# Adjacency turned once, expert chains in banks of their own, and a new order

## The diff under test

ScalarE copies each batch's turned adjacency out of PSUM in the convolution stage into an SBUF tile for all 8 batches; both layers multiply by that tile, and the second loading and turning go. The expert chains of batches 2 and 3 get banks of their own (the two of t_maxima), and the last batch's sums and gates go to a bank of t_scores. The first four degrees use a bank of t_maxima. The lists of all engines in the last stage are reordered.

```diff
+            def keep_adj(b):
+                act.wait_ge(s["adj_psum"], b + 1)
+                act.activation(c["adjT"][:, b, :], p_adj[:, :], ACT.Copy).then_inc(s["adj_kept"], 1)
...
             def weigh(b, q):
-                dve.wait_ge(s["adj_psum"], b + 1)
+                dve.wait_ge(s["adj_kept"], b + 1)
                 dve.wait_ge(s["expo_ready"], (b + 1) * J)
-                dve.tensor_tensor(aT[:, q, :, :], expo[:, q, :, :], p_adj[:, :].rearrange("p (j n) -> p j n", j=J),
+                dve.tensor_tensor(aT[:, q, :, :], expo[:, q, :, :], c["adjT"][:, b, :].rearrange("p (j n) -> p j n", j=J),
...
+    CHAIN_BANKS = (p_f[:, :], p_f[:, :], p_m[:, 0, :], p_m[:, 1, :])
+    EARLY_DEGREES = 4
...
+    def low(b):
+        return CHAIN_BANKS[b][:, 0:N]
+    def high(b):
+        return CHAIN_BANKS[b][:, N:2 * N]
+    def sums_bank(b):
+        return p_t[:, 0, :] if b == B_OWN - 1 else p_a[:, :]
+    def degree_bank(i):
+        return p_m[:, 0, :] if i < EARLY_DEGREES else p_f[:, :]
...
-        for i in range(B):
-            after(sp, s["adj_psum"], i - 1)
-            sp.dma_start(adj[:, i % 2, :, :], d["adj"][batch(i)].rearrange("(j p) m -> p j m", p=P))\
-              .then_inc(adj_loaded[i % 2], 16)
...
-        def turn_adj(i):
-            pe.wait_ge(adj_loaded[i % 2], 16 * (i // 2 + 1))
-            for m in range(J):
-                for j in range(J):
-                    last = pe.transpose(p_adj[:, m * N + j * P:m * N + (j + 1) * P],
-                                        adj[:, i % 2, j, m * P:(m + 1) * P], ident[:, :])
-            last.then_inc(s["adj_psum"], 1)
...
         def weight_sums(b):
+            pe.wait_ge(s["weighed"], (b + 1) * 6)
...
         def second_layer(b):
-            pe.matmul(f0, w_fc[:, 1, :], fc1n[:, :], start=False, stop=True, skip_group_check=True)\
+            pe.matmul(low(b), w_fc[:, 1, :], fc1n[:, :], start=False, stop=True, skip_group_check=True)\
...
         # the end of TensorE's list
+        weight_sums(3)
+        pe.wait_ge(s["fx_ready"], 2)
+        turn_layers(0)
         pe.wait_ge(s["out_ready"], 7)
         values(3, 1)
-        pe.wait_ge(s["gateT_ready"], 3)
+        pe.wait_ge(s["u2_var"], 1)
         first_layer(1)
         widen_gates(2)
         gates(3)
         pe.wait_ge(s["fc1_ready"], 2)
+        turn_fout(0)
         second_layer(1)
-        weight_sums(3)
+        turn_sums_gates(3)
+        mix(2)
...
         mix(3)
+        turn_mix(3)
+        turn_fout(1)
         pe.wait_ge(s["fc1_ready"], 3)
-        turn_mix(3)
         second_layer(2)
-        pe.wait_ge(s["fc2_ready"], 3)
         final_gates(1)
...
             dve.tensor_tensor(weights[:, i % SLOTS, two, :], att[:, i % 2, two, :],
-                              p_adj.rearrange("p (o n) -> p o n", o=1).broadcast_to([P, 2, J * N]), ALU.mult)\
+                              c["adjT"][:, batch(i):batch(i) + 1, :].broadcast_to([P, 2, J * N]), ALU.mult)\
```

More of the change, by code:

```diff
@@ L625, in turn_adj @@
             def turn_adj(b, q):
-                after(pe, s["aT_ready"], b)
+                after(pe, s["adj_kept"], b)
                 pe.wait_ge(adj_loaded[q], 16 * (b // 2 + 1))
@@ L1250, in degrees @@
             for j in range(J):
-                last = pe.transpose(f1[:, j * P:(j + 1) * P], degT[:, i % 2, j * P:(j + 1) * P], ident[:, :])
+                last = pe.transpose(degree_bank(i)[:, N + j * P:N + (j + 1) * P], degT[:, i % 2, j * P:(j + 1) * P], ident[:, :])
             last.then_inc(s["degree_psum"], 1)
@@ L1366, in weight_sums @@
                     for h in range(H):
-                        last = pe.matmul(a0[rows(h), to * P:(to + 1) * P], to_row[:, e, :],
+                        last = pe.matmul(sums_bank(b)[rows(h), to * P:(to + 1) * P], to_row[:, e, :],
                                          weights[:, (b * 3 + n) % (2 * SLOTS), h, e * P:(e + 1) * P],
@@ L1375, in gates @@
             for e in range(E):
-                last = pe.matmul(a1[rows(e), :], w_gate[:, e, :], outT[:, b % 2, :, e, :], start=True, stop=True,
+                last = pe.matmul(sums_bank(b)[rows(e), N:2 * N], w_gate[:, e, :], outT[:, b % 2, :, e, :], start=True, stop=True,
                                  tile_position=(0, e * HD), skip_group_check=True)
@@ L1390, in turn_gate_weights @@
             for j in range(J):
-                last = pe.transpose(f1[0:H * E, j * P:(j + 1) * P], flat(g_scaled[:, j * H:(j + 1) * H, :]),
+                last = pe.transpose(high(b)[0:H * E, j * P:(j + 1) * P], flat(g_scaled[:, j * H:(j + 1) * H, :]),
                                     ident[:, :])
@@ L1412, in turn_mix @@
             for j in range(J):
-                last = pe.transpose(f1[:, j * P:(j + 1) * P], mixT[:, j * P:(j + 1) * P], ident[:, :])
+                last = pe.transpose(high(b)[:, j * P:(j + 1) * P], mixT[:, j * P:(j + 1) * P], ident[:, :])
             last.then_inc(s["u_psum"], 1)
@@ L1418, in turn_fx @@
             for j in range(J):
-                last = pe.transpose(f0[:, j * P:(j + 1) * P], flat(unit[:, j * H:(j + 1) * H, :]), ident[:, :])
+                last = pe.transpose(low(b)[:, j * P:(j + 1) * P], flat(unit[:, j * H:(j + 1) * H, :]), ident[:, :])
             last.then_inc(s["fx_psum"], 1)
@@ L1435, in mix_layers @@
             pe.wait_ge(s["fc2_ready"], b + 1)
-            pe.matmul(f1, centre[:, :], fxT[:, :], start=True, stop=False, skip_group_check=True)
-            pe.matmul(f1, centre[:, :], fc2m[:, :], start=False, stop=True, skip_group_check=True)\
+            pe.matmul(high(b), centre[:, :], fxT[:, :], start=True, stop=False, skip_group_check=True)
+            pe.matmul(high(b), centre[:, :], fc2m[:, :], start=False, stop=True, skip_group_check=True)\
               .then_inc(s["mix2_psum"], 1)
@@ L1442, in turn_layers @@
             for j in range(J):
-                last = pe.transpose(f0[:, j * P:(j + 1) * P], mix2T[:, j * P:(j + 1) * P], ident[:, :])
+                last = pe.transpose(low(b)[:, j * P:(j + 1) * P], mix2T[:, j * P:(j + 1) * P], ident[:, :])
             last.then_inc(s["u2_psum"], 1)
@@ L1448, in turn_fout @@
             for j in range(J):
-                last = pe.transpose(f1[:, j * P:(j + 1) * P], flat(unit2[:, j * H:(j + 1) * H, :]), ident[:, :])
+                last = pe.transpose(high(b)[:, j * P:(j + 1) * P], flat(unit2[:, j * H:(j + 1) * H, :]), ident[:, :])
             last.then_inc(s["fo_psum"], 1)
@@ L1499, in tensor @@
         turn_result(0)
-        pe.wait_ge(s["ah_ready"], 6)
-        turn_adj(3)
+        degrees(1)
+        pe.wait_ge(s["lin_ready"], 3)
+        turn_x(4)
+        degree_rows(2)
+        project_qk(4)
+        project_lin(3)
+        turn_x(5)
+        pe.wait_ge(s["att_ready"], 8)
+        score(4)
+        project_qk(5)
         pe.wait_ge(s["degree_ready"], 2)
-        degree_rows(2)
-        project_lin(3)
+        degrees(2)
         pe.wait_ge(s["y_ready"], 1)
         result(1)
[L1507 to L1514, removed]
         pe.wait_ge(s["degree_ready"], 3)
@@ L1556, in tensor @@
+        project_lin(6)
+        pe.wait_ge(s["xT_ready"], 8)
+        degree_rows(5)
+        pe.wait_ge(s["kv_ready"], 1)
+        turn_result(3)
+        pe.wait_ge(s["q_ready"], 1)
+        project_qk(7)
+        pe.wait_ge(s["degT_ready"], 6)
+        degree_rows(6)
+        pe.wait_ge(s["qk_ready"], 8)
+        maxima(0, 0, 0)
+        pe.wait_ge(s["lin_ready"], 7)
+        degrees(5)
         pe.wait_ge(s["att_ready"], 14)
         score(7)
-        pe.wait_ge(s["ah_ready"], 14)
-        queries(0)
@@ L1578, in tensor @@
[L1578 to L1584, removed]
+        pe.wait_ge(s["top_ready"], 1)
+        maxima(0, 0, 1)
+        pe.wait_ge(s["degT_ready"], 7)
+        pe.wait_ge(s["degree_ready"], 6)
+        turn_ex(1)
+        pe.wait_ge(s["y_ready"], 4)
+        result(4)
         pe.wait_ge(s["top_ready"], 2)
         maxima(0, 1, 0)
-        pe.wait_ge(s["y_ready"], 6)
@@ L1588, in tensor @@
-        result(6)
-        pe.wait_ge(s["sx_ready"], 2)
-        degrees(7)
+        pe.wait_ge(s["exT_ready"], 2)
+        degrees(6)
+        turn_result(4)
+        result(5)
+        pe.wait_ge(s["degree_ready"], 7)
+        project_lin(7)
         pe.wait_ge(s["top_ready"], 3)
         maxima(0, 1, 1)
-        pe.wait_ge(s["yT_ready"], 7)
-        keys_values(1)
+        pe.wait_ge(s["lin_ready"], 8)
+        degree_rows(7)
+        pe.wait_ge(s["y_ready"], 5)
+        turn_result(5)
+        pe.wait_ge(s["degT_ready"], 8)
@@ L1595, in tensor @@
+        multiply_sx(1)
         turn_ex(2)
@@ L1597, in tensor @@
         maxima(0, 2, 0)
+        pe.wait_ge(s["sx_ready"], 2)
+        degrees(7)
+        pe.wait_ge(s["y_ready"], 6)
+        keys_values(1)
         pe.wait_ge(s["degree_ready"], 8)
-        project_lin(7)
+        multiply_sx(2)
         pe.wait_ge(s["top_ready"], 5)
         maxima(0, 2, 1)
-        pe.wait_ge(s["lin_ready"], 8)
-        multiply_sx(2)
+        turn_ex(3)
```

(264 more changed lines are left out.)

406 lines of the change are left out of this document (159 added, 247 removed).

## What the kernel has to compute

```python
x = x + L0_gnn(layernorm(x), adj)     # convolution, distances, A = exp(-dist) * adj, GRU
x = x + L0_ffn(layernorm(x))          # 30 recurrent steps
x = x + L1_gnn(layernorm(x), adj)     # sigmoid attention times adj, degrees, layer norm
x = x + L1_ffn(layernorm(x))          # 4 heads x 4 experts
...
# third layer
att = sigmoid(einsum('bhxd,bhyd->bhxy', q, k) * scale)
adj_h = adj[:, None] * att
deg = sum(adj_h, -1);  dis = where(deg > 0, deg ** -0.5, 0)
Y = einsum('bhxy,bhyd->bhxd', dis[..., :, None] * adj_h * dis[..., None, :], X)
...
# fourth layer
att = softmax(einsum('bnesd,bntd->bnest', q, k) * d ** 0.5 + causal)
out = einsum('bnest,bntd->bnesd', att, v)
gs = softmax(out @ gate_w + gate_b)              # over the experts
mixed = einsum('bnsed,bnse->bnsd', out, gs)
hn = layernorm(mixed + resid)
hx = layernorm(relu(hn @ fc1 + b1) @ fc2 + b2 + hn)
result = hx * softmax(hx @ fgate)
```

## Baseline

| | us |
|---|---|
| time, median of 3 | 660.3 |
| time of the profiled execution | 660.78 |
| its span on the slowest core | 658.8 |
| TensorE busy, 480 to 500 us | 18.81 of 20 |
| TensorE busy, 520 to 540 us | 19.98 of 20 |
| TensorE busy, 540 to 560 us | 19.98 of 20 |
| TensorE busy, 580 to 600 us | 18.28 of 20 |
| TensorE busy, 620 to 640 us | 11.26 of 20 |
| TensorE busy, 640 to 659 us | 6.97 of 19 |
| ScalarE busy, 80 to 120 us | 11.85 of 40 |

### Its profile

The page is one execution under the profiler, slowest core; times in us unless marked ns, Lnnn a source line. Parts: engine busy times, 40 slices in busy tenths (PEclk is TensorE's granted clock), DMA queues, the critical chain, the costliest instruction groups (busy, mean ns, idle before and its releaser), DMA issues. The chain is left out here.

```text
span 658.8 us, 13569 instructions; the slowest of 8 cores (648.8 to 658.8 us)
## 1 busy us (share of the span) xinstructions
PE 598.4 (91%) x4646; PEld 426.1 (65%) x4646; DVE 467.5 (71%) x1531; ACT 374.8 (57%) x1019; POOL 349.8 (53%) x607
## 2 busy tenths in 40 slices
PE   2799999998899999999999999959998899999653
PEld 1688888886577777777777777746665465565422
DVE  3554555449799999999999999954779645752333
ACT  1122222234588889888888898817673665432111
POOL 2371111114699999999999999941666400020221
PEclk9999999998999999999999999978999699998665
DMA  7120001000000000000000000010100000000000
GB/s 205 34 61 17 1 1 33 1 1 0 1 1 1 1 1 1 2 1 1 2 1 2 1 1 1 1 48 19 48 18 1 2 2 1 3 2 9 0 8 17
DMA packets 11192, 9.16 MB, mean 14 GB/s; under 512 B 3061, under 2 KB 10614, under 8 KB 11126
## 3 DMA queue, kind: packets, MB, share of 16 engines
q1 hardware_dynamic: 10624, 8.29, 4.5%
q10 hardware_dynamic: 502, 0.02, 0.0%
HBM read 7.77 MB, written 0.52 MB: 13 GB/s over the span
## 5 line engine op out<-in xcount | busy, mean ns | idle before, releaser
L866 POOL TENSOR_TENSOR r_scale<-r_spread,minus_half 128x2 f32<-128x2 f32 x240 | 169.6, 707 | 30.9 <-DVE r_spread L986 18.8
L60 DVE BATCH_NORM_STATS2 r_bn<-r_h 128x6 f32<-128x256 f32 x240 | 103.4, 431 | 7.8 <-ACT r_h L929 2.4
L929 ACT ACTIVATE r_h<-r_h 128x256 f32<-128x256 f32 x240 | 98.3, 410 | 0.0
L872 POOL TENSOR_SCALAR r_h<-r_h,r_scale 128x128 f32<-128x128 f32 x210 | 79.2, 377 | 0.0
L968 DVE TENSOR_SCALAR r_h<-r_h,r_scale 128x128 f32<-128x128 f32 x240 | 73.6, 307 | 1.6 <-POOL r_scale L866 1.6
L909 PE MATMUL c_gate<-ffn_w,r_hT 128*128 128x128 f32 x384 | 68.3, 300 | 0.0
L909 PEld LDWEIGHTS c_gate<-ffn_w,r_hT 128*128 128x128 f32 x384 | 50.0, 190 | 11.5
L986 DVE TENSOR_SCALAR r_spread<-r_bn 128x2 f32<-128x2 f32 x240 | 52.2, 218 | 0.1
L83 POOL TENSOR_TENSOR rstd<-var,minus_half 128x2 f32<-128x2 f32 x24 | 17.5, 732 | 55.8 <-DVE var L77 55.8
L2594 POOL TENSOR_TENSOR t_u_rstd<-t_u_var,minus_half 128x8 f32<-128x8 f32 x4 | 6.6, 1642 | 71.2 <-DVE t_u_var L2308 71.2
L925 ACT ACTIVATE r_t<-c_gate 128x256 f32<-128x256 f32 x92 | 35.4, 384 | 11.0 <-PE c_gate L909 3.9
(11 more groups left out here) (354 smaller groups left out, 1513.4 us busy)
## 6 DMA issues: line engine op xcount, KB each, us to landing
g_adj<-in_adj SPq DMA_DIRECT2D x8, 256.0 KB, 3.3
t_adj<-in_adj SPq DMA_DIRECT2D x8, 256.0 KB, 2.6
x<-in_x SPq DMA_DIRECT2D x8, 128.0 KB, 6.1
g_w<-in_conv SPq DMA_DIRECT2D x1, 576.0 KB, 11.2
g_w<-in_conv SPq DMA_DIRECT2D x1, 512.0 KB, 10.3
out<-x SPq DMA_DIRECT2D x4, 128.0 KB, 1.8
g_w<-in_wih SPq DMA_DIRECT2D x1, 384.0 KB, 11.8
w_late<-in_w_late SPq DMA_DIRECT2D x1, 322.0 KB
```

The lines of the kernel that those rows point to most:

```text
L60: return dve.bn_stats(six, two_tiles.rearrange("p t d -> p d t"))
L866: pool.tensor_tensor(scale[:, g, :], spread[:, g, :], c["minus_half"][:, 0:TG], ALU.pow)\
L872: pool.tensor_scalar(h[:, g, a, :], h[:, g, a, :], scale[:, g, a:a + 1], 1.0, ALU.mult, ALU.mult)\
L929: act.activation(h[:, g, :, :], h[:, g, :, :], ACT.Silu).then_inc(silu_done, 1)
```

## On the chip

New time over old: 0.970, so faster.

The kernel with the change takes 640.7 us (median of 4 runs, 640.15 to 643.11) against 661.65 us for the kernel before in the same comparison: a ratio of 0.970, 95% interval 0.966 to 0.975. The gain by the ratio is 20 us; the prediction was a gain of 11.8 us, from 660.3 to 648.5 us. Where an execution in the chip's slower state is among those of a kernel, as the one of 672.6 us among the four of before here, it counts in the medians of this document and not in the ratios. The profile of the kernel after is of the execution that took 643.1 us.

The account below looks back on a forecast made before the run. TensorE was taken to bound the kernel from 441 to 600 us, then chains of small dependent steps; 2.6 + 5.4 + 4.5 = 12.5 us of gain, less 0.7 for new waits, gave 648.5 us, 8 in 10 between 641 and 658.

Parts of the forecast that it names:

- the end of the kernel is a chain of small steps: After TensorE's busy stretch (441 to 600 us), until 655 us, chains of small, dependent steps were claimed to set the end.
- the forecast 12.5 us: Whole kernel: the summed gain, 2.6 + 5.4 + 4.5 us, before 0.7 us was left for new waits.
- 8.0 were for the adjacency: Attention stage: 2.6 us from its earlier start and 5.4 us from the dropped transposes.
- 4.5 for the end: Kernel's end: batches 2 and 3 no longer share one bank, 3.5 us at two handoffs, 4.5 with smaller waits.
- the adjacency's load: Attention stage's start: TensorE stands for this load; without it x can be turned some 2.6 us sooner, TensorE's queue following.
- the 5.4 us of transposes: Attention stage: 32 transposes of the adjacency on TensorE go, 5.4 us, on the path because TensorE hardly idles there.
- the sharing of the bank: Last chains: batches 2 and 3 wait for each other in one bank; separate banks save 4.5 us, smaller waits included.
- two handoffs of the last chain: Kernel's end: fc1n (638.2) to second layer (640.14), fc2m (642.1) to next product (643.72); 3.5 us claimed for bank sharing.
- waits that the new order brings: Reordered lists of the last stage: 0.7 us allowed against the gain, giving 648.5 us.
- the last sums' new place: Kernel's end: last weight sums, 3.9 us of TensorE, ahead of the last values; part of the case for 664 us.
- the way to end slower: End and busy stretch: some 8 us of new waits in each, 664 us; slower by over 2% had chance 0.05.
- eight more reads of PSUM: Convolution stage: added on ScalarE, claimed to cost nothing, since ScalarE idles two thirds of it and TensorE never waits.

## Looking back

### Why the prediction was right in direction and too small

The main cause of the measured outcome: the steps of the last expert batches were interleaved anew at the end of the engines' lists, which banks of their own allow. With the banks and only that tail of the order, and nothing else of the change, the kernel took 645.2 us against 661.4, 16 of the some 20 us; the banks without it took 660.9 us against 661.1. From the product that gates the last batch's experts to the last store of x the cores' median fell from 53.5 to 34.7 us by that. The other 4.5 us, 645.2 to 640.7 us, came from the new order ahead of the tail together with the kept adjacency; this is a difference between two comparisons whose intervals overlap a little (0.973 to 0.978 and 0.966 to 0.975), so its size is rough.

The direction was right, and that the end of the kernel is a chain of small steps which the change shortens was right too. That 640.7 us lies as near to the 648.5 us as it does owes something to luck: of the forecast 12.5 us, 8.0 were for the adjacency, which brought nothing by itself, and 4.5 for the end, which brought 16, so two errors of opposite sign were added.

- The prediction said that the adjacency's load holds up the stage's start by 2.6 us, on the path. The load did hold it up: x is now turned 1.1 us after VectorE starts on it, where it was 4.3, so 3.2 us sooner. But that shift didn't reach the end by itself. With the adjacency kept alone the kernel took 662.5 us, not less than 661.1.
- It said that the 5.4 us of transposes are on the path because TensorE is busy almost without a gap. This step failed. A busy TensorE was not the bound: the transposes filled places in TensorE's list where it would have waited for the degrees on VectorE, and without them it waits there, 2.0 us in one place. On two cores with the same share of lower clock, up to the last gates product, TensorE was busy for 3.6 us less and idle for 3.8 us more with the adjacency kept. The kept adjacency cost 1.5 us in the old order, 1.9 with the banks and 3.5 with the new tail. With the new order ahead of the tail the kernel took 8.0 us less than without it; how much of that this order would give without the kept adjacency was not tried.
- It put the sharing of the bank at 4.5 us, by two handoffs of the last chain. Both handoffs went, from 1.96 and 1.58 us to 0.14 and 0.06, but the term was mis-sized: from the last gates product to the end the cores' median fell from 53.5 to 33.9 us, and on the slowest cores from 53.6 to 37.8. Half of it lies ahead of the stretch that was read: on the slowest cores the last gates product to the last product of the mix took 25.2 us before and 17.5 after, mainly because the weight sums no longer stand between the gates and their copy (5.2 us) and because eight matmuls no longer run at the lower clock behind 3.86 us of idle TensorE (3.78 us before, 2.02 after). The rest of the chain took 28.4 and 20.3. And the prediction took the bank for the cause of the two handoffs. What stood between was TensorE's list: two steps of batch 2, for which TensorE waited 3.19 and 1.20 us, and with banks of their own in the old order it waited the same 3.19 and 1.20 us.
- It left 0.7 us for waits that the new order brings, and gave a loss by the last sums' new place as the way to end slower. The runs show no loss: with the last sums put back, in place and bank, the kernel took 643.3 us, 2.5 more, by intervals that overlap. In their new place they delay the last gates by 1.6 us, and the tail behind the gates is shorter, by 4.9 us in the median of the cores and by 1.0 on the slowest.
- It said that eight more reads of PSUM in the convolution stage cost nothing. The runs leave that open: the attention stage starts between 435.1 and 438.0 us on the cores before, between 436.8 and 440.9 after, and between 435.9 and 440.0 in the kernel with the banks and the tail, which doesn't have these reads. By the cores' medians the five kernels with the reads start it at 438.0 to 438.9 us and the three without at 437.2 to 437.9, so a cost of up to some 1 us isn't excluded.

### What to carry to other kernels

Where engines run fixed lists, a freed resource is worth only what the lists are rewritten to use: test the resource in the old order, and the order by itself where that is possible. Work on a busy engine may be filler for a wait; before its time is put in a sum, ask what the instruction behind it waits for. What looks like a wait for a bank may be a step of another chain that stands between in the list. In a tail of dependent chains, measure from the last step that all chains share to the end, not a few handoffs of the last chain, and put work that nothing waits for (here the sums) before, not between, two steps that a chain needs together. Where the cores of one execution fall in two groups by their clock, compare cores of the same group, not medians.

### What the runs showed of the hardware

The same program with the same gap gets another clock on different cores. In the kernel before TensorE has a gap of some 2 us between 508 and 518 us on every core; behind it the granted clock stays at full speed on five cores and falls to half on cores 2, 6 and 7. Stretches of 5 us, first core 4, which keeps its clock, then core 6 of before:

```profile
510.00:515.00 5.00, 3.10 (x52) 1.70 (x48) 3.99 (x13) 4.67 (x7) 3.93 (x6) 1.00 0.00 0
515.00:520.00 5.00, 5.00 (x70) 2.58 (x70) 4.07 (x7) 3.80 (x7) 1.19 (x2) 1.00 0.01 3
520.00:525.00 5.00, 4.98 (x44) 2.47 (x42) 2.19 (x4) 4.60 (x10) 0.13 (x1) 1.00 0.00 0
```

```profile
515.00:520.00 5.00, 3.37 (x40) 2.07 (x40) 2.85 (x8) 3.56 (x6) 3.71 (x5) 0.61 0.00 0
520.00:525.00 5.00, 5.00 (x66) 1.89 (x62) 2.93 (x3) 2.22 (x5) 0.00 (x0) 0.50 0.01 3
525.00:530.00 5.00, 4.98 (x30) 2.35 (x30) 1.38 (x6) 3.33 (x4) 0.71 (x1) 0.87 0.00 0
```

0.50 is 1.2 GHz, 1.00 is 2.4 GHz. Core 6 needed 163.2 us from the first t_xn to the last gates, core 4 155.9, in one execution of one program, and since the time is that of the slowest core, the kernel pays for it. Both were idle for much the same time in it, 9.6 and 10.2 us; the clock was at its lower level for some 7 us on core 4, all at the stage's start, and for some 24 us on core 6, 14 of them at the start and 10 behind this gap (worked out from the granted clock in slices of 2 us). The Trainium skill, "TensorE: Matmul & The Clock Gate", section "What's actually happening", says that the same kernel may get a different number of slow matmuls from run to run; that is said of runs, and this trace shows the like between the cores of one run.

The kernel after has such falls on every core, two of them on most, and its 8 spans lie within 7 us (634.4 to 641.3), where those of before lay within 10 (648.8 to 658.8). With the adjacency kept alone all eight cores have such a fall between 42 and 92 us behind the first t_xn, where before five of the eight had none. Their median up to the last gates was 162.6 us instead of 156.0, while the longest hardly moved (164.4 against 163.2). Other executions bear it out: the median of the cores' spans is 655.5 us over 25 executions of before, 655.4 over 10 with the banks alone and 658.8 over 10 with the adjacency kept alone, and of 80 spans with the adjacency kept none is under 654 us, where 74 of 200 are before. So a change can make most cores slower and hardly touch the time. Why it did, whether by more gaps or by their moved position, was not shown.
